# Moving TensorE's waits for products ahead of the last tile of the group before, in a recommendation tower

## The diff under test

From stage 6 on, the wait for the product of a group is put ahead of the last tile of the group before it. At the end of a stage the wait for the next stage's bank goes to the same place. A bank that layer 0 or layer 1 used was awaited with three semaphores; now only with the last one of the three that ScalarE raises. The first six stages keep their waits where they were, with the shorter bank wait.

```diff
+AHEAD_FROM = 6
...
+            def await_bank(n):
+                was, its = STAGES[n - Y_BANKS]
+                if was == 0:
+                    pe.wait_ge(both_ready, 4 * its + 2)
+                elif was == 1:
+                    pe.wait_ge(both_ready, 4 * its + 4)
+                else:
+                    pe.wait_ge(x3_ready, 2 * (its + 1))
+
+            def await_product(product):
+                if on_pool(*product):
+                    pe.wait_ge(z_pool, POOL_PRODUCTS.index(product) + 1)
+                else:
+                    pe.wait_ge(z_vector, DVE_PRODUCTS.index(product) + 1)
...
-                if n >= Y_BANKS:
-                    was, its = STAGES[n - Y_BANKS]
-                    if was == 0:
-                        pe.wait_ge(x1_ready, 4 * (its + 1))
-                        pe.wait_ge(x1_copied, 4 * (its + 1))
-                        pe.wait_ge(both_ready, 4 * its + 2)
-                    elif was == 1:
-                        pe.wait_ge(x2_ready, 4 * (its + 1))
-                        pe.wait_ge(x2_copied, 4 * (its + 1))
-                        pe.wait_ge(both_ready, 4 * its + 4)
-                    else:
-                        pe.wait_ge(x3_ready, 2 * (its + 1))
...
                 for g, (a, b) in enumerate(GROUPS[layer]):
                     product = (layer, part, g)
-                    if on_pool(*product):
-                        pe.wait_ge(z_pool, POOL_PRODUCTS.index(product) + 1)
-                    else:
-                        pe.wait_ge(z_vector, DVE_PRODUCTS.index(product) + 1)
+                    number = PRODUCTS.index(product)
+                    if n < AHEAD_FROM or (n == AHEAD_FROM and g == 0):
+                        if g == 0 and n >= Y_BANKS:
+                            await_bank(n)
+                        await_product(product)
                     for t in range(a, b):
+                        if t == b - 1 and n >= AHEAD_FROM and number + 1 < len(PRODUCTS):
+                            if g + 1 == len(GROUPS[layer]):
+                                await_bank(n + 1)
+                            await_product(PRODUCTS[number + 1])
```

## The computation

```python
def _L0_rec_ref(embeddings, W0, W1, W2):
    x0 = embeddings
    xk = x0
    outs = []
    for W in (W0, W1, W2):
        xk = jax.nn.relu(jnp.einsum('bmd,bhd,mhk->bkd', x0, xk, W))
        outs.append(jnp.sum(xk, axis=2))
    return jnp.concatenate(outs, axis=1)
...
z = _L0_rec_ref(e, L0_rec_W0, L0_rec_W1, L0_rec_W2)
h = jnp.concatenate([z, dense_ctx], axis=1)
h = jnp.maximum(h @ W_top1 + b_top1, 0.0)
h = jnp.maximum(h @ W_top2 + b_top2, 0.0)
y = h @ W_top3
```

## The kernel as it stood

| | |
|---|---|
| time, median of 3 runs | 347.77 us (346.95 to 347.94) |
| profiled execution | 346.86 us, span 345.1 us |
| TensorE matmul busy | 290.9 us (84%), 2512 records |
| VectorE busy | 276.7 us (80%) |
| GpSimd busy | 273.1 us (79%) |
| ScalarE busy | 149.6 us (43%) |
| products of VectorE, 111 | 2282 ns each |
| products of GpSimd, 33 | 4566 ns each |

### Its profile

The page is one execution under the profiler, slowest core; times in us unless marked ns, Lnnn a source line. Parts: engine busy times, 40 slices in busy tenths (PEclk is TensorE's granted clock), DMA queues, the critical chain, the costliest instruction groups (busy, mean ns, idle before and its releaser), DMA issues. The chain is left out here.

```text
span 345.1 us, 6193 instructions
## 1 busy us (share of the span) xinstructions
PE 290.9 (84%) x2512; PEld 185.2 (54%) x2512; DVE 276.7 (80%) x160; ACT 149.6 (43%) x397; POOL 273.1 (79%) x166
## 2 busy tenths in 40 slices
PE   0004848999999999999999999999999999979985
PEld 0002525655555556666565666665656567556654
DVE  0014919999999999799999999799999985498830
ACT  1003172737273636437272729154545455280412
POOL 4777878899899897895989887977989995958930
PEclk9999696999999999999999999999999999999999
DMA  7486979596958394939476767649394920840000
GB/s 210 96 298 247 378 230 385 205 398 217 344 200 328 112 383 129 402 111 331 180 273 256 281 256 279 265 152 372 99 378 152 391 79 19 322 198 1 2 0 2
DMA packets 21807, 77.30 MB, mean 224 GB/s; under 512 B 4145, under 2 KB 11185, under 8 KB 13458
## 3 DMA queue, kind: packets, MB, share of 16 engines
q1 hardware_dynamic: 16018, 73.47, 55.8%
q0 software_dynamic: 4096, 1.06, 2.8%
q10 hardware_dynamic: 1664, 2.36, 2.4%
HBM read 74.78 MB, written 2.10 MB: 223 GB/s over the span
## 5 line engine op out<-in xcount | busy, mean ns | idle before, releaser
L290 DVE TENSOR_TENSOR z<-ps_x,wide 128x2048 f32<-128x2048 f32 x111 | 248.3, 2282 | 41.2 <-DMA wide<-x_rows 24.0
L444 PE MATMUL ps_y<-z,w 128*64 128x256 f32 x1776 | 211.7, 390 | 46.4 <-DVE z L290 46.1
L444 PEld LDWEIGHTS ps_y<-z,w 128*64 128x64 f32 x1776 | 128.1, 140 | 122.1 <-issue 49.8
L234 POOL TENSOR_TENSOR z_own<-x_copy,wide 128x2048 f32<-128x2048 f32 x33 | 150.5, 4566 | 19.1 <-PE ps_y L444 10.2
L219 POOL DMA_INDIRECT x<-in_tables_dram,idx x128 | 122.0, 953 | 35.3 <-issue 34.3
L322 ACT ACTIVATE ps_x<-ps_y 64x256 f32<-64x256 f32 x128 | 45.7, 357 | 117.0 <-PE ps_y L444 114.3
L444 PE MATMUL ps_y<-z_own,w 128*64 128x256 f32 x528 | 62.1, 379 | 0.0
L322 ACT ACTIVATE x_copy<-ps_y 64x256 f32<-64x256 f32 x128 | 48.5, 379 | 3.2
L444 PEld LDWEIGHTS ps_y<-z_own,w 128*64 128x64 f32 x528 | 38.1, 137 | 18.9
L322 ACT ACTIVATE x<-ps_y 64x256 f32<-64x256 f32 x32 | 12.2, 380 | 44.6 <-PE ps_y L444 44.2
L322 ACT ACTIVATE both<-ps_y 64x256 f32<-64x256 f32 x64 | 24.2, 379 | 1.6
(11 more groups left out here) (12 smaller groups left out, 18.1 us busy)
## 6 DMA issues: line engine op xcount, KB each, us to landing
wide<-x_rows SPq DMA_DIRECT2D x64, 1024.0 KB, 8.8
base<-x_rows SPq DMA_DIRECT2D x16, 256.0 KB, 2.9
x<-in_tables_dram,idx POOLq DMA_INDIRECT x128, 4.5
x_rows<-x SPq DMA_DIRECT2D x16, 128.0 KB, 1.8
w<-in_w_dram ACTq DMA_DIRECT2D x1, 1024.0 KB, 7.7
top<-in_W_top_dram ACTq DMA_DIRECT2D x1, 512.0 KB, 8.0
top1a<-in_W_top_dram ACTq DMA_DIRECT2D x1, 256.0 KB, 7.0
w<-in_w_pairs_dram ACTq DMA_DIRECT2D x1, 160.0 KB, 2.6
```

The costliest lines, as they stand in the source:

```text
L234: nc.gpsimd.tensor_tensor(z_own[:, n % OWN_SLOTS], one[:].unsqueeze(1).broadcast_to([P, 4, PW]), wide[part % WIDE_SLOTS][:, 4 * g:4 * g + ...
L290: nc.vector.tensor_tensor(z[:, n % ZSLOTS], one.unsqueeze(1).broadcast_to([P, 4, PW]), wide[part % WIDE_SLOTS][:, a:b, :], ALU.mult).then_ ...
L444: mm = nc.tensor.matmul(ps_y[K * c:K * c + K, bank, 0:HALF], weights, moving[:, c * HALF:(c + 1) * HALF], start=t == 0, stop=t == total - 1)
```

## On the chip

The kernel now needs 0.79% more time.

The changed kernel took 350.05 us (median of 8 runs, 348.14 to 352.16) against 347.36 us for the kernel before (8 runs, 345.05 to 349.81). The ratio is 1.0079, with a 95% interval of 1.0043 to 1.0115: slower by 0.8%.

What follows compares the result with a forecast made beforehand. VectorE was taken to bound the long middle and TensorE the end. With the end about even, about 0.3 us of net gain from the middle gave 347.5 us, with a range of 345.2 to 349.3.

Steps and rivals of the forecast that it cites:

- VectorE sets the pace in the middle: Between 100 and 280 us: VectorE is busy for 175.22 of 180 us, TensorE for 173.08.
- The step from it: Middle: what TensorE saves mostly becomes a longer VectorE wait; a faster TensorE could return perhaps 1 us of 4.8.
- The middle was expected to return about 0.3 us net: Long middle, 100 to 280 us: about 0.3 us of net gain is left there, giving 347.5 us.
- The way to the slower side: Stage ends: held last tile delays the rectified result by the wait plus 0.42 us; half a dozen on VectorE's path give 349.5.
- The price of a held tile: Where the product is not there, the last tile, four matmuls of 0.104 us, 0.42 us, also waits and is done afterwards.
- The gain: Group boundaries with semaphores already up: at most 0.06 us saved each; 0 to 0.85 us for fourteen groups from 308 us.
- The 0.06: Boundary cost limit: groups take 1.73 us each, against 1.66 us for 16 matmuls at 0.104 us spacing inside a group.
- The end stretch: End, where TensorE is the limit: two held tiles can cost 0.84 us together, against 0 to 0.85 saved; about even.

## Afterwards

### Why the prediction was wrong

The prediction gave 347.5 us, in a range of 345.2 to 349.3; the kernel took 350.05 us, 0.8% slower than before.

The main cause: awaiting a product ahead of the last tile of the group before puts that tile, 0.43 us of TensorE, behind the product's arrival wherever TensorE is waiting. For the third layer-1 product of each part, that arrival lies on a ring: TensorE finishes the stage, ScalarE rectifies its result and the next one, and VectorE needs these for the next part's products. On this ring the result lay ready for only 0.33 us before VectorE took it, of which 0.24 us could be given up. So the time from one part to the next grew from 17.40 to 17.59 us. With this one product alone awaited early, the traced time from part 2 to part 13 grew as much as with the whole change (2.63 us; 2.57 with the whole change). The third product of layer 2 lies on a second ring that also had 0.33 us; it shows only when the first is relieved (17.53 us). With just these two awaited at the start of their own groups again, and all else of the change kept, the kernel took 346.45 us against 346.39 before (ratio 0.9999, interval 0.9966 to 1.0033) and a part took 17.39 us.

Step by step:

- That VectorE sets the pace in the middle was right (175.22 of 180 us busy). The step from it failed: that what happens to TensorE there mostly turns into a longer or shorter wait. So the sum priced held tiles (those that now wait for the next product) at the end only and had no term for those of the middle. The step may do for a faster TensorE; no run tried that. For a later one it holds only up to the time for which the results that come back through ScalarE lie ready for VectorE, and that was 0.33 us, less than one tile. It could have been read from the trace of before: ScalarE's rectified result ended at 176.44 us and VectorE's product on it started at 176.77.
- The middle was expected to return about 0.3 us net. From part 2 to part 13 it lost 2.57 us (202.71 against 200.14). In seven of these eleven steps a part costs 0.19 to 0.20 us. The other four are two pairs around a slice of the MLP, of 0.01 and 0.60 us. There VectorE was already waiting for ScalarE before the change (two waits, 4.1 us), so nothing was in hand, and these two waits grew to 5.0 us. That is again the tile held for layer 1's third product: with it alone awaited early they were 5.0 us, with all but it 4.1.
- The way to the slower side that the prediction named was near the mechanism: a held tile makes a rectified result late, and the time given was 349.5 us. But it looked for it in the last tile of a stage, half a dozen times. It lies in the tile before a stage's third group, in every part: with only layer 1's third product awaited early a part took 17.60 us, and with the last tiles of stages held, but not those before the third groups of layers 1 and 2, 17.39.
- The price of a held tile, 0.42 us, was right: four matmuls in the traces, 0.43 us more from the product's arrival to ScalarE's start, and 0.43 us more per part when a second tile was held (355.14 us in all).
- The gain, put at 0 to 0.06 us per boundary, was nothing. The 0.06 was a misreading: it took the 31 steps within a row of 32 matmuls as equal. The records start in pairs, 7 ns apart, with 209 ns to the next pair, and it is the same 209 to 210 ns from one group to the next (the last groups of the kernel before, from 320.90 us on). So 16 matmuls take 1.73 us within a group too, and a boundary costs nothing that could be saved. The last three groups of TensorE that meet no wait take 5.18 us from the first start to the fourth group's, before (332.99 - 327.81) and after (334.13 - 328.95). With one bank wait in place of three and nothing else changed the ratio was 0.9993.
- The end stretch was called about even, with two held tiles of 0.42 us against what the boundaries give back. The second of them cost its tile, 0.43 us. The first cost less, about 0.2: TensorE now came there late, and its two groups took 3.64 us (306.69 to 310.33) against 3.46 without a wait. A third, which was not foreseen, cost 0.17 us behind a product of GpSimd, and nothing was given back. That the drift of the middle doesn't show whole in the span is due to a wait of 2.87 us for part 15's load, which shrank to 0.26 us.

What stays open: the two profiled executions differ by 1.28 us (346.86 and 348.14), the medians by 2.7. A second trace of the changed kernel, in an execution of 350.17 us, has the same 17.60 us per part. It differs from the first one mainly at the start: VectorE's first layer-1 product of part 2 comes at 68.83 us against 67.53 (67.99 in the kernel before). From there to the end of the span they lose 1.6 and 1.7 us on the kernel before (spans of 346.2 and 347.6 us against 345.1). That is near the lower edge of what the interval of the ratio allows (0.43%, 1.5 us). Whether the rest of the 2.7 us is scatter, or lies in the parts ahead of part 2 or in executions without a trace, is not shown.

### What to carry to other kernels

An engine that often waits isn't free to be late: before work is put behind a wait, follow the result around to the engine that sets the pace and read how long it lay ready there before it was used; that time, less what passes even when the engine is waiting, is the budget, once per round. Here it was 0.33 us less 0.09, against a tile of 0.43, and the small remainder, 0.19 us, came back in part after part. An engine that is busy 97% of a stretch can still be on a ring with its neighbours, and then a list of its idle times hardly shows it; the distance of the same instruction from one round to the next does.

### What the runs showed of the hardware

Semaphores that are already up cost TensorE nothing that can be measured here: groups of 16 matmuls follow each other every 1.73 us (5.18/3), whether the wait stands between them or one tile ahead, and the step from one group to the next, 209 to 210 ns, is that between two pairs of matmul records inside a group. The Trainium skill, Perfetto Trace Analysis, section "Per-instruction lifecycle: what the profiler-reported window actually captures", says that an instruction is pushed into a wait queue and that the sequencer can then decode the next one, and that the wait lies outside the profiled window. The equal spacing agrees with a wait that is hidden in this way, though no run here shows the queue itself.

A pause of under 0.2 us of VectorE, repeated in every part, is in no list of waits of this profile; it showed only as a row of four products of 9.07 us in place of 8.89.
